# A transformer block on one core: which token sits in which partition of a row transfer

## The chip, the cores and the metric

One core of a Trainium2 chip. The metric is the device time of one execution in microseconds (us), the median of three runs. TensorE is called PE here, VectorE DVE, ScalarE ACT, GpSimd POOL and SyncE SP, as in the profile.

## What is computed

16 sequences of 512 tokens, 256 features, float32, so 8192 tokens. In short:

```python
x = x + layernorm(attention_block(layernorm(x)))
x = x + layernorm(moe(layernorm(x)))
# attention_block(h): xn = layernorm(h) * gamma + beta; q, k, v of 16 heads of width 16
#                     h + softmax(q k^T / 4) v W_out^T + b_out, within each sequence
# moe(h): softmax router over 8 experts, top 2, weights = softmax of the 2 probabilities,
#         sum over the 2 of weight * (silu(h Wg) * (h Wu)) Wd, hidden width 512
```

Attention needs no order of the tokens within a sequence, as long as queries, keys, values and the rows added back are all in the same order. Everything else is computed token by token.

## The kernel before

The program runs in five stages, each a block of instruction streams for the five engines, with a barrier between blocks.

**prepare_weights** loads the first sequence (`xa`, L93), weights and biases on SP's queue, turns the weights, writes filler into the routing table `table_d` (L110, 10 KB in each of 128 partitions), and builds constants on POOL, among them `where` (L152 and L153): for each partition, tile and choice, the row of `pair_d` in which that token's expert output is to land.

**attention** is a software pipeline over the 16 sequences, with work of up to six of them in one round (`body(b)`, b from -2 to 18), and an order of work that is written out by hand (`USES` for PE and its banks, `extras` for ACT and DVE). A sequence is held as 4 tiles of 128 tokens, `[128 partitions, 4, 256]`. PE makes scores twice, once for the row maxima (L659) and once transposed for the exponentials (L666). Query and key stacks go through DRAM and come back, a quarter of the heads at a time, in six loads on SP's queue (`stack`, L418). All transfers of whole sequences are issued by POOL, through the helper `rows` (L456): the input `xa` (L500), the store of `y` (L549), and later `xp` (L510) and `yp` (L514) for the residual sums, the store of `x2` (L544), and the store of the normed rows in two float16 parts, `xn2_d` (L505, also 1 KB a token). POOL also does small arithmetic, ranks the tokens of each expert (`enter`) and scatters 16-byte entries into the table (L492).

A table entry holds a token's row in `xn2_d`, its weight and its row in `pair_d`. Entries of one expert are in the order of the tiles, and within a tile in that of the partitions.

**route** scales and splits the expert weights (loads on SP's queue, L1030).

**experts** runs 136 tiles of 128 table entries: SP loads the entries (L1187), POOL gathers the rows of `xn2_d` (L1202), PE transposes them (L1231) and runs the three matrix products (L1244 to L1269), ACT and DVE work between them, POOL scatters the weighted result into `pair_d` (L1212). POOL's order is scatter of tile i, then gather of tile i+4. After the first eight tiles' entries SP also issues 12 loads of 512 tokens of `x2` that the last stage needs (`rows_ahead`, L1191). They are called `x_ahead` in the profile.

**finish** takes 16 pieces of 512 tokens: SP loads the two expert outputs of each token from `pair_d` (`f_acc`, L1389, two loads of 512 KB) and, for the last four pieces, `x2` (`f_xs`, L1393). Buffers are three deep. DVE adds the two (L1438) and takes statistics (L1441, L1444), POOL makes the reciprocal root (L1402 to L1406) and adds the residual (L1418), ACT applies the norm (L1458) and issues the store (L1453).

In every row transfer a piece of 512 tokens was seen as

```python
def rows(dram, i):
    return dram[bass.ts(i, 512), :].rearrange("(t p) h -> p t h", p=P)
```

so partition p holds tokens p, 128+p, 256+p and 384+p, four separate rows of 1 KB in DRAM.

Of the kernel before, what the change touches and what calls it, by code (L numbers as in the profile page):

```python
# [13 lines left out]
P = 128  # L14
# [21 lines left out]
def carry(eng, passed):  # L36


    eng.sem_inc(passed, 1)


def clears(T):

    return 1 + -(-(E * region(T) // P) // (5 * P))


def prepare_weights(nc, W, x, w_qkv, b_qkv, w_out, b_out, gamma, beta, xn2_d, table_d, cleared):


    with ExitStack() as ctx:  # L50
        def sb(name, shape, dt=F32):
            return ctx.enter_context(nc.sbuf_tensor(name, shape, dt))
# [28 lines left out]
        T = xn2_d.shape[0] - P  # L81
        rows = table_d.shape[0] // P
# [3 lines left out]
        iota_i = sb("iota_i", [P, 32], I32)  # L86
# [3 lines left out]
        with nc.Block() as block:  # L90
            @block.sync
            def _(sp):
                sp.dma_start(W["xa"][:], x[0].rearrange("(t p) h -> p t h", p=P)).then_inc(W["x_first"], 16)  # L93
                with nc.allow_non_contiguous_dma(reason="bias and gamma columns, once"):
                    sp.dma_start(wq_in[:], w_qkv.rearrange("(t p) h -> p t h", p=P)).then_inc(loaded, 16)
                    sp.dma_start(wo_in[:], w_out.rearrange("(t p) h -> p t h", p=P)).then_inc(loaded, 16)
                    sp.dma_start(beta_rows[:], beta.unsqueeze(0).to_broadcast([P, 256])).then_inc(loaded, 16)
                    sp.dma_start(bo_rows[:], b_out.unsqueeze(0).to_broadcast([P, 256])).then_inc(loaded, 16)
                    sp.dma_start(gamma_col[:], gamma.rearrange("(c p) -> p c", p=P)).then_inc(loaded, 16)
                    sp.dma_start(bq_col[:], b_qkv.rearrange("(c p) -> p c", p=P)).then_inc(loaded, 16)  # L100

                sp.wait_ge(zeros_ready, 1)
                sp.dma_start(xn2_d[T:, :], zeros[:]).then_inc(cleared, 16)
                table = table_d.rearrange("(p r) c -> p (r c)", p=P)
                sp.wait_ge(filler_step, 13)
                for n in range(0, rows, 5 * P):
                    m = min(5 * P, rows - n)
                    sp.dma_start(table[:, 4 * n:4 * (n + m)], filler[:].rearrange("p a q c -> p (a q c)")[:, 0:4 * m]).then_inc(cleared, 16)  # L110
                sp.wait_ge(cleared, 16 * clears(T))

            @block.gpsimd
            def _(pool):
                nc.gpsimd.memset(filler[:], 0).then_inc(filler_step, 1)
                pool.wait_ge(filler_step, 1)
                for n in range(5):
                    nc.gpsimd.iota(filler[:, n, :, 0], pattern=[[1, P]], base=T, channel_multiplier=0).then_inc(filler_step, 1)
                    pool.wait_ge(filler_step, n + 2)


                nc.gpsimd.iota(filler[:, :, :, 2], pattern=[[P, 5], [1, P]], base=0, channel_multiplier=rows).then_inc(filler_step, 1)
                pool.wait_ge(filler_step, 7)
                nc.gpsimd.iota(dest_base[:], pattern=[[0, 1]], base=0, channel_multiplier=1).then_inc(filler_step, 1)
                pool.wait_ge(filler_step, 8)
                nc.gpsimd.memset(W["ident"][:], 0.0).then_inc(ident0, 1)
                pool.wait_ge(ident0, 1)
                nc.gpsimd.affine_select(out=W["ident"][:], in_=W["ident"][:], compare_op=ALU.not_equal, fill=1.0,
                                        base=0, pattern=[[-1, P]], channel_multiplier=1).then_inc(ident_ready, 1)

                n = 0

                def step(ins):
                    nonlocal n
                    n += 1
                    ins.then_inc(router_const, 1)
                    pool.wait_ge(router_const, n)
                step(nc.gpsimd.memset(W["before"][:], 1.0))

                step(nc.gpsimd.affine_select(out=W["before"][:], in_=W["before"][:], compare_op=ALU.is_gt, fill=0.0,  # L140
                                             base=0, pattern=[[1, P]], channel_multiplier=-1))
                step(nc.gpsimd.memset(W["ones"][:], 1.0))
                step(nc.gpsimd.memset(W["block"][:], 512.0))
                step(nc.gpsimd.memset(W["pay"][:], 0))
                step(nc.gpsimd.iota(iota_i[:, 0:32], pattern=[[0, 4], [-1, E]], base=E, channel_multiplier=0))
                step(nc.gpsimd.tensor_copy(W["first"][:].rearrange("p t e -> p (t e)"), iota_i[:, 0:32]))
                step(nc.gpsimd.iota(iota_i[:, 0:E], pattern=[[region(T), E]], base=0, channel_multiplier=0))
                step(nc.gpsimd.tensor_copy(W["place"][:], iota_i[:, 0:E]))

                for k in range(KE):  # L150
                    for c in range(2):
                        step(nc.gpsimd.iota(iota_i[:, 0:4], pattern=[[P, 4]], base=c * k * T - 512, channel_multiplier=1))  # L152
                        step(nc.gpsimd.tensor_copy(W["where"][:, :, k, c], iota_i[:, 0:4]))  # L153


                nc.gpsimd.memset(W["v_aug"][:], 0.0).then_inc(ones_done, 1)
                nc.gpsimd.memset(W["k_st"][0:KR].bitcast(F32), 0.0).then_inc(ones_done, 1)
                nc.gpsimd.memset(W["neg_half"][:], -0.5).then_inc(ones_done, 1)
                pool.wait_ge(ones_done, 3)
                nc.gpsimd.memset(W["v_aug"][:, :, :, HD:HD + 1], 1.0).then_inc(ones_done, 1)  # L160
                pool.wait_ge(ones_done, 4)
# [110 lines left out]
def attention(nc, W, x, y_d, x2_d, xn2_d, table_d, qk_d, mt_d, router, w_src, w_max, cleared):  # L272
# [6 lines left out]
    with ExitStack() as ctx:  # L279
# [7 lines left out]
        xa = W["xa"]  # L287
# [106 lines left out]
        with nc.Block() as block:  # L394
            @block.sync
            def _(sp):
                sp.dma_start(wr[:], router.rearrange("(c p) e -> p c e", p=P)).then_inc(wr_in, 16)

                def write_qk(i, c):

                    wait(sp, free["qk"], 4 * i + 2 * c + 2)
                    carry(sp, sp_passed)
                    wait(sp, stack_in[2 * c], 96 * i)
                    wait(sp, stack_in[2 * c + 1], 96 * i)
                    for part, src in enumerate((qk_hi, qk_lo)):
                        for k in range(2):
                            sp.dma_start(qk_d[2 * k + part, c * P:(c + 1) * P, :], src[:, 2 * c + k, :].bitcast(F32)).then_inc(qk_w[c], 16)
# [39 lines left out]
            def _(pool):  # L447
# [6 lines left out]
                    wait(pool, rstd[k], steps * i + first + 2)  # L454

                def rows(dram, i):  # L456
                    return dram[bass.ts(i, 512), :].rearrange("(t p) h -> p t h", p=P)

                number = [0]

# [521 lines left out]
def region(T):  # L982


    return -(-(T // P + E) // 16) * 16 * P
# [139 lines left out]
def experts(nc, R, table_d, xn2_d, pair_d, x2_d, T):  # L1125
# [5 lines left out]
    with ExitStack() as ctx:  # L1131
        def sb(name, shape, dt=F32):
            return ctx.enter_context(nc.sbuf_tensor("e_" + name, shape, dt))
# [8 lines left out]
        h = sb("h", [P, 2, F])  # L1142
# [18 lines left out]
        def wait(eng, s, value):  # L1161
            if not (isinstance(value, int) and value <= 0):
                eng.wait_ge(s, value)

        def steps(eng, body, once=None):

            for k in range(U):
                body(k, k, 0)
            if once:
                once()  # L1170
            with eng.Fori(1, NTL // U - 1) as o:
                for k in range(U):
                    body(o * U + k, k, o)
            for k in range(U):
                body(NTL - U + k, k, NTL // U - 1)
# [4 lines left out]
        with nc.Block() as block:  # L1180
            @block.sync
            def _(sp):
                def body(i, k, o):

                    off = sp.value_load(R["tile_off"][0:1, bass.ds(i, 1)], min_val=0, max_val=E * RT - P)
                    wait(sp, stored[k % 4], 16 * (2 * o + k // 4 - 1))
                    sp.dma_start(pair[:, k, :], table_d[bass.ds(off, P), :]).then_inc(pair_in[k], 16)  # L1187
                def rows_ahead():

                    for n in range(ahead(T)):  # L1190
                        sp.dma_start(R["x2_ahead"][:, n], x2_d[n * 512:(n + 1) * 512, :].rearrange("(t p) h -> p t h", p=P)).then_inc(R["x2_ahead_in"], 16)  # L1191

                steps(sp, body, rows_ahead)

# [159 lines left out]
def ahead(T):  # L1354

    return min(T // 512, 12)


def finish(nc, R, pair_d, x2_d, out, T):
# [3 lines left out]
    with ExitStack() as ctx:  # L1363
# [13 lines left out]
        normed, summed = sem("normed"), sem("summed")  # L1377

        def rows(dram, i):
            return dram[i * 512:(i + 1) * 512, :].rearrange("(t p) h -> p t h", p=P)  # L1380

        with nc.Block() as block:  # L1382
            @block.sync
# [151 lines left out]
```

## Time and profile before

| | |
|---|---|
| median of 3 runs | 2395.62 us |
| lowest and highest run | 2390.79 and 2398.06 us |
| span of the profiled execution | 2387.5 us (its own time is not listed beside it; the median run lies 8.1 us above this span) |
| PE / DVE / ACT / POOL busy | 79% / 61% / 47% / 33% of the span |
| attention, from 26 to 1505 us | with the barrier behind it |
| experts, from 1556 to 2293 us | |
| finish, from 2293 to the end | 94.7 us |

The page's 40 slices show the stages: PE is busy for nine tenths in attention and again in experts, and idle at both ends and in the middle. The DMA engines are full at the start, where the weights are split, at the start of experts, and in finish. The time of a stage is the distance between its first and last instruction; in a row of waits, the time is how long the engine named first sat idle, and the one behind the arrow is what ended that.

### The profile page before, as it was taken

The numbers are of one execution on the slowest core, as the hardware profiler recorded it, in microseconds if no ns is written. First come the engines' busy times: TensorE is split into PE (matmuls) and PEld (weight loads), VectorE is DVE, ScalarE is ACT, GpSimd is POOL, SyncE is SP. The second block draws the span as 40 slices with busy tenths as digits, with TensorE's granted clock in tenths as the row PEclk, the third lists the DMA queues.
The fourth block names the chain that finished last, engine by engine and source line by source line (L and its number), as shares of the span: only waits on it lengthen the run. The fifth ranks groups of instructions, "written<-read, shape, count | busy, mean of one in ns | idle before, by whom it ended". The sixth has DMA issues, their size and how long they took to land. (4 is left out here: it accounts for less than half of the span.)

```text
span 2387.5 us, 41643 instructions
## 1 busy us (share of the span) xinstructions
PE 1887.3 (79%) x11191; PEld 1124.4 (47%) x11192; DVE 1460.8 (61%) x3045; ACT 1129.0 (47%) x2067; POOL 794.0 (33%) x1093
## 2 busy tenths in 40 slices
PE   2877898999899999999898962069989899888920
PEld 1434455555555555555555531045555555555510
DVE  5666877877787878777777732634444344434366
ACT  2344555655565556556555540434444444444423
POOL 5010121332343233223322336023333333333348
PEclk9888989988998999899989885589999999999965
DMA  6365454545544453445444310641111111111167
GB/s 181 69 175 102 111 116 97 131 79 109 112 116 77 111 124 96 98 94 127 88 108 99 82 36 19 211 143 50 53 49 51 51 49 53 49 53 49 52 206 262
DMA packets 157396, 234.90 MB, mean 98 GB/s; under 512 B 42128, under 2 KB 87056, under 8 KB 157072
## 3 DMA queue, kind: packets, MB, share of 16 engines
q1 hardware_dynamic: 109472, 127.35, 24.8%
q0 software_dynamic: 30832, 85.75, 11.5%
q10 hardware_dynamic: 17024, 20.97, 2.7%
q8 instruction: 32, 0.52, 0.1%
q14 instruction: 36, 0.29, 0.0%
HBM read 146.31 MB, written 87.69 MB: 98 GB/s over the span
## 5 line engine op out<-in xcount | busy, mean ns | idle before, releaser
L936 DVE TENSOR_REDUCE a_mx<-sm 128x1 f32<-128x512 f32 x1024 | 686.6, 684 | 297.5 <-PE sm L659 292.7
L757 ACT ACTIVATE a_probs<-stp 128x512 f32<-128x512 f32 x1024 | 576.9, 597 | 592.7 <-PE stp L666 588.7
L659 PE MATMUL sm<-k_st,q_st 96*128 96x512 f32 x1024 | 490.6, 482 | 103.7 <-DMA k_st<-qk_d 76.0
L666 PE MATMUL stp<-q_st,k_st 98*128 98x512 f32 x1024 | 430.6, 422 | 5.0 <-DMA q_st<-mt_d 3.5
L659 PEld LDWEIGHTS sm<-k_st,q_st 96*128 96x128 f32 x1024 | 208.1, 203 | 423.3 <-issue 184.6
L638 PE MATMUL cacc<-a_probs,v_aug 128*32 128x512 f32 x2048 | 302.4, 665 | 43.7 <-ACT a_ctx_t L700 42.7
L1212 POOL DMA_INDIRECT pair_d<-e_yw,e_pair x136 | 134.2, 987 | 415.6 <-ACT e_yw L1310 293.5
L1349 DVE COPY e_h_t<-ps_h 128x1024 f16<-128x1024 f16 x136 | 94.1, 692 | 243.9 <-PE ps_h L1254 243.9
L666 PEld LDWEIGHTS stp<-q_st,k_st 98*128 98x128 f32 x1024 | 207.9, 204 | 39.4 <-ACT a_probs L757 11.2
L1316 ACT ACTIVATE e_h_s<-e_h 128x512 f16<-128x512 f32 x136 | 85.6, 629 | 253.8 <-DVE e_h L1343 253.8
L451 POOL TENSOR_SCALAR a_rs<-a_st 128x4 f32<-128x4 f32 x48 | 11.0, 229 | 523.8 <-DVE a_st L774 523.8
L1202 POOL DMA_INDIRECT e_xg<-xn_d,e_pair x136 | 131.4, 966 | 98.7 <-DMA e_pair<-table_d 53.8
L1343 DVE SCALAR_TENSOR_TENSOR e_h<-ps_u,u_scale,e_sg 128x512 f32<-128x512 f32 x136 | 102.1, 751 | 95.3 <-PE ps_u L1246 95.3
L1231 PE MATMUL ps_x<-e_ident,e_xg 128*128 128x128 f16 x544 | 54.0, 222 | 130.1 <-DMA e_xg<-xn_d,e_pair 125.2
L1346 DVE TENSOR_TENSOR e_h_s<-e_h,e_h_s 128x512 f16<-128x512 f32 x136 | 94.2, 693 | 95.8 <-ACT e_h_s L1316 95.8
L1267 PE MATMUL ps_y<-we_hi,e_h_t 128*128 x544 | 148.3, 273 | 0.9 <-DVE e_h_t L1349 0.9
L1268 PE MATMUL ps_y<-we_hi,e_h_t 128*128 x544 | 148.3, 273 | 0.0
L1269 PE MATMUL ps_y<-we_lo,e_h_t 128*128 x544 | 148.3, 273 | 0.0
L492 POOL DMA_INDIRECT table_d<-pay,a_row_i x128 | 127.4, 995 | 47.7 <-issue 34.0
L1327 ACT ACTIVATE e_sg<-ps_g,g_scale 128x512 f32<-128x512 f32 x136 | 93.4, 687 | 90.4 <-PE ps_g L1246 90.4
L1305 ACT ACTIVATE e_x_t<-ps_x 128x512 f16<-128x512 f16 x136 | 80.8, 594 | 74.0 <-PE ps_x L1231 74.0
L638 PEld LDWEIGHTS cacc<-a_probs,v_aug 128*32 128x32 f32 x2048 | 43.3, 112 | 148.6 <-ACT a_probs L757 76.8
(222 smaller groups left out, 3404.0 us busy)
## 6 DMA issues: line engine op xcount, KB each, us to landing
q_st<-qk_d SPq DMA_DIRECT2D x192, 128.0 KB, 3.9
k_st<-qk_d SPq DMA_DIRECT2D x192, 128.0 KB, 5.6
qk_d<-a_qk_hi SPq DMA_DIRECT2D x64, 256.0 KB, 2.3
qk_d<-a_qk_lo SPq DMA_DIRECT2D x64, 256.0 KB, 2.7
f_acc<-pair_d SPq DMA_DIRECT2D x32, 512.0 KB, 6.3
y_d<-a_y POOLq DMA_DIRECT2D x16, 512.0 KB, 4.7
a_xp<-in_L_attn_hidden_states POOLq DMA_DIRECT2D x16, 512.0 KB, 5.5
a_yp<-y_d POOLq DMA_DIRECT2D x16, 512.0 KB, 6.2
```

Source lines behind the costliest of these rows:

```text
L492: pool.indirect_dma_start(table_d, bass.IndirectOffsetOnAxis(ap=row_i[:, t, k:k + 1], axis=0), pay[:, t, k, :], None).then_inc(entered, 16)
L638: last = te.matmul(cacc[32 * h:32 * h + 32, :], v_aug[:, jq, HG * gq + h, :], probs[:, jq % 2, h, :], start=(jq == 0), stop=(jq == 3), ski ...
L659: te.matmul(sm[r % 2][:], q_st[0:KR, ga, j, r * P:(r + 1) * P], k_st[0:KR, ga, j, :], start=True, stop=True).then_inc(sm_full, 1)
L666: te.matmul(stp[r % 2][:], k_st[0:KM, g, r, j * P:(j + 1) * P], q_st[0:KM, g, r, :], start=True, stop=True).then_inc(st_full, 1)
L757: sc.activation(probs[:, j % 2, r, :], stp[r % 2][:], ACT.Exp, scale=HD ** -0.5).then_inc(exp_done, 1)
L936: ve.reduce_max(mx[:, ga % 2, 4 * j + r:4 * j + r + 1], sm[r % 2][:], AX_X).then_inc(max_done[r % 2], 1)
L1202: pool.indirect_dma_start(xg[:, k % 4, :], None, xn2_d, bass.IndirectOffsetOnAxis(ap=pair[:, k, 0:1], axis=0)).then_inc(x_in[k % 4], 16)
L1212: pool.indirect_dma_start(pair_d, bass.IndirectOffsetOnAxis(ap=pair[:, k, 2:3], axis=0), yw[:, k % 4, :], None).then_inc(stored[k % 4], 16)
L1267: te.matmul(out, hh_, weight("hi", e, 2, cols), start=(c == 0), stop=False)
L1268: te.matmul(out, hl_, weight("hi", e, 2, cols), start=False, stop=False)
L1269: last = te.matmul(out, hh_, weight("lo", e, 2, cols), start=False, stop=(c == 3))
L1343: ve.scalar_tensor_tensor(out=h[:, k % 2, :], in0=ps_u[k % 2][:], scalar=R["u_scale"][:], in1=sg[:, k % 2, :], op0=ALU.mult, op1=ALU.mult) ...
```

## The change

Every row transfer now puts token 4p+t, not 128t+p, at partition p of tile t. The four rows of a partition are then neighbours in DRAM, one piece of 4 KB. The constants from which `where` is made follow the new order; nothing else changes, and no instruction is added or removed.

```diff
+def by_partition(rows):
+    return rows.rearrange("(p t) h -> p t h", p=P)
...
-                sp.dma_start(W["xa"][:], x[0].rearrange("(t p) h -> p t h", p=P)).then_inc(W["x_first"], 16)
+                sp.dma_start(W["xa"][:], by_partition(x[0])).then_inc(W["x_first"], 16)
...
-                        step(nc.gpsimd.iota(iota_i[:, 0:4], pattern=[[P, 4]], base=c * k * T - 512, channel_multiplier=1))
+                        step(nc.gpsimd.iota(iota_i[:, 0:4], pattern=[[1, 4]], base=c * k * T - 512, channel_multiplier=4))
...
                 def rows(dram, i):
-                    return dram[bass.ts(i, 512), :].rearrange("(t p) h -> p t h", p=P)
+                    return by_partition(dram[bass.ts(i, 512), :])
...
-                        sp.dma_start(R["x2_ahead"][:, n], x2_d[n * 512:(n + 1) * 512, :].rearrange("(t p) h -> p t h", p=P)).then_inc(R["x2_ahead_in"], 16)
+                        sp.dma_start(R["x2_ahead"][:, n], by_partition(x2_d[n * 512:(n + 1) * 512, :])).then_inc(R["x2_ahead_in"], 16)
...
         def rows(dram, i):
-            return dram[i * 512:(i + 1) * 512, :].rearrange("(t p) h -> p t h", p=P)
+            return by_partition(dram[i * 512:(i + 1) * 512, :])
```

## Rows read from the trace of the kernel before

**Rows 1.** Stages by windows: length, busy time of engines, PE's clock, DMA share, GB/s

```profile
120.00:1400.00 1280.00, 1148.77 (x5947) 660.28 (x5944) 960.43 (x2182) 711.71 (x1351) 361.02 (x584) 0.93 0.47 105
...
1600.00:2292.80 692.80, 614.11 (x4707) 385.78 (x4705) 279.62 (x393) 294.69 (x522) 253.90 (x260) 1.00 0.17 50
2292.80:2387.50 94.70, 0.00 (x0) 0.00 (x0) 69.72 (x160) 33.07 (x64) 75.19 (x64) 0.50 0.88 288
```

**Rows 2.** DMA queues of 30 to 40 us: packets, MB, share of 16 engines

```profile
q10 hardware_dynamic: 1014, 1.97, 55.4%
q0 software_dynamic: 288, 1.05, 33.3%
```

**Rows 3.** One round of attention, timeline of POOL, SP and PE, 795 to 810 us

```profile
795.28 2.37 POOL L516 TENSOR_TENSOR a_yp<-a_yp,bo 128x1024 f32<-128x1024 f32 x1 [6.08 <-DMA a_yp<-y_d]
...
800.77 1.26 SPq L418 DMA_DIRECT2D q_st<-qk_d  x3
...
809.01 0.50 PE L659 MATMUL sm<-k_st,q_st 96*128 96x512 f32 x1 [2.98 <-DMA k_st<-qk_d]
```

**Rows 4.** Drain of attention, timeline, 1419 to 1431 us

```profile
1419.16 0.81 POOL L505 DMA_DIRECT2D xn_d<-a_xn_s  x1
...
1420.75 0.76 POOL L514 DMA_DIRECT2D a_yp<-y_d  x1
1428.07 2.33 POOL L516 TENSOR_TENSOR a_yp<-a_yp,bo 128x1024 f32<-128x1024 f32 x1 [6.56 <-DMA a_yp<-y_d]
1430.50 0.69 DVE L821 TENSOR_TENSOR a_a<-misc,a_yp 128x512 f32<-128x512 f32 x1 [14.70 <-POOL a_yp L516]
```

**Rows 5.** Stretches of full DMA, by windows, columns as in rows 1

```profile
27.50:32.50 5.00, 0.00 (x0) 0.00 (x0) 2.94 (x5) 1.39 (x4) 3.74 (x7) 1.00 1.01 383
1570.00:1580.00 10.00, 7.98 (x63) 5.15 (x62) 4.96 (x7) 4.36 (x9) 1.97 (x2) 1.00 1.08 347
```

**Rows 6.** DMA queue of the filler store, 12 to 20 us, columns as in rows 2

```profile
q1 hardware_dynamic: 144, 1.31, 38.7%
```

**Rows 7.** Start of experts, timeline, 1565 to 1585 us

```profile
1565.86 14.35 SPq L1191 DMA_DIRECT2D x_ahead<-x_d  x12
...
1576.77 0.97 POOL L1202 DMA_INDIRECT e_xg<-xn_d,e_pair  x1 [0.30 <-issue]
...
1583.31 0.61 PE L1231 MATMUL ps_x<-e_ident,e_xg 128*128 128x128 f16 x4 [4.61 <-DMA e_xg<-xn_d,e_pair]
1583.71 0.63 PE L1244 MATMUL ps_g<-we_hi,e_x_t 128*128 x1
...
1590.34 0.38 PE L1244 MATMUL ps_g<-we_hi,e_x_t 128*128 x1
```

**Rows 8.** Gathers (tile e_xg) and PE's wait for them, 1600 to 2290 us

```profile
PE ps_x L1231 <- DMA e_xg<-xn_d,e_pair: 63.7, 66, 2.6
...
DMA to landing us min/median/max: 2.6/2.8/3.8
```

**Rows 9.** DVE's adds of the expert outputs in finish, timeline

```profile
2298.25 1.22 DVE L1438 TENSOR_TENSOR f_s<-f_acc 128x1024 f32<-128x1024 f32 x1 [16.20 <-DMA f_acc<-pair_d]
...
2349.03 1.23 DVE L1438 TENSOR_TENSOR f_s<-f_acc 128x1024 f32<-128x1024 f32 x1
...
2353.96 1.23 DVE L1438 TENSOR_TENSOR f_s<-f_acc 128x1024 f32<-128x1024 f32 x1
...
2362.58 1.83 DVE L1438 TENSOR_TENSOR f_s<-f_acc 128x1024 f32<-128x1024 f32 x1 [3.78 <-DMA f_acc<-pair_d]
...
2368.20 1.23 DVE L1438 TENSOR_TENSOR f_s<-f_acc 128x1024 f32<-128x1024 f32 x1 [2.02 <-DMA f_acc<-pair_d]
...
2373.81 1.23 DVE L1438 TENSOR_TENSOR f_s<-f_acc 128x1024 f32<-128x1024 f32 x1 [2.16 <-DMA f_acc<-pair_d]
```

**Rows 10.** Finish by windows, columns as in rows 1

```profile
2300.00:2353.00 53.00, 0.00 (x0) 0.00 (x0) 51.77 (x117) 20.74 (x40) 49.56 (x43) 0.50 0.95 310
...
2360.00:2372.00 12.00, 0.00 (x0) 0.00 (x0) 6.97 (x20) 3.30 (x7) 7.96 (x9) 0.50 1.09 368
```

## The prediction

> **What bounds the kernel now.** I cut the span into stages with the windows view, because an average over stages with different limits says nothing about a transfer [rows 1]. In attention and in experts PE is busy for 1149 of 1280 us and 614 of 693 us, and the DMA engines for 0.47 and 0.17 of the time. There a faster transfer is worth only what some engine waits for it. In finish it is the other way round: no PE, and DMA at 0.88. So the queue view says what a transfer looks like, the waits and the timeline say where one is waited for, and the rest of the work is to price those places. There are four: the drain of attention, the start of experts, and the head and the tail of finish.
>
> Rounds of attention hold most of the row transfers and none of the gain. In a round shown, `yp` has landed at 795.28 (POOL itself waited 6.08 us for it), the stack loads are issued from 800.77, and the one wait of PE for a DMA, 2.98 us at 809.01, is for those stack loads, which do not change [rows 3]. What POOL waits for there is cover: POOL is busy 361 of 1280 us.
>
> **What the change touches.** No instruction is added or removed, so no term for issue. Each transfer of 512 KB keeps its bytes, its queue and its place; its DRAM pieces go from 512 of 1 KB to 128 of 4 KB. First, who is already large? The q0 queue is POOL's. In 30 to 40 us it carries two row transfers, 1.05 MB in 288 packets, 3.6 KB each, while the queue beside it moves its 2 KB pieces one a packet (1.97 MB in 1014) [rows 2]. POOL's transfers thus already travel in packets of about 4 KB made of four rows. The change in packet size falls on the transfers of SP's and ACT's queues: `x_ahead`, `f_acc`, `f_xs` and the output.
>
> **The price of a packet.** A stretch with only 2 KB packets moves 383 GB/s, one with only 1 KB packets (`x_ahead`) 347 GB/s [rows 5]. Over 16 engines that is 85.6 ns for 2 KB and 47.2 ns for 1 KB, so 38.4 ns a KB and 8.8 ns a packet. For 4 KB this gives 162 ns, or 404 GB/s (an estimate from the two rows). The filler store checks it: 128 pieces of 10 KB, 1.31 MB, took 0.387 x 8 us x 16 engines = 49.5 us of engine time, 26.5 GB/s an engine or 423 GB/s for 16 [rows 6], against 417 by the estimate. It also shows that a long piece stays one packet (144 packets in all). I take 404 for loads: a full stretch shrinks by 14%; ends 347 and 423.
>
> The first row here speaks against a rule. The Trainium skill (DMA: Bandwidth & Descriptors, Specifications) puts the minimum transfer for line rate at 512 B; by that 1 KB pieces would gain nothing and the sum below would be 0. The same page (Why small descriptors are slow) puts the overhead at some 3 cycles a packet beside one cycle per 32 bytes; by that four packets of 35 cycles would become one of 131, 6% instead of 14%, and the sum would be about halved.
>
> **The parts.**
>
> 1. *Drain of attention.* POOL issues `xn2`, `xp`, `yp` from 1419.16 on, waits 6.56 us for `yp`, and DVE has waited 14.70 us for POOL [rows 4]; the normalisations, the router and the table scatters of the last sequences queue up behind it, so it counts in full. 1.57 MB land between 1419.16 and 1428.07, 176 GB/s, well below what packets allow, and packets stay as they are. What shrinks is the number of rows a packet is made of. Ends: 0; and, if the bytes went at 404 GB/s (3.9 us) and only the 2.8 us of a small transfer's landing [rows 8] stood beside them, 8.9 - 6.7 = 2.2. I take 1.0, near the middle, as no row shows a POOL transfer of long pieces.
>
> 2. *Start of experts.* 12 loads of `x_ahead` are issued from 1565.86 on. 6.29 MB take 18.1 us at 347 GB/s and 15.6 us at 404. A gather issued at 1576.77, in the middle of it, lets PE start only at 1583.31, after 4.61 us idle; then some nine matrix products run at the lower of PE's two clock levels, 0.63 us long against 0.38 later: at 0.25 each some 2 us more [rows 7]. Landing is 6.5 us here against a median of 2.8 [rows 8]. The gather shares the engines with a load that is faster by 14%, but each packet it waits behind is four times as long. Ends: the wait and the slow clock both go, 6.6 gained; or the gather waits for the end of the burst, about 1582.2 + 2.8 = 1585.0, against 1583.3 now, 1.7 lost. I take 1.0 gained (14% of 6.5).
>
> 3. *Head of finish.* DVE waits for the first pair, which is 1.05 MB: 3.0 us at 347 GB/s, 2.6 at 404. Gain 0.4; the rest of the 16.20 us is the end of experts [rows 9]. Ends 0 and 0.5.
>
> 4. *Body of finish.* POOL is busy 49.6 of 53 us and paces it [rows 10]: adds follow each other 4.93 us apart, 2349.03 to 2353.96 [rows 9]. A faster DMA gains nothing. The 12 residual loads are there already, so DMA moves 1.57 MB a piece, 4.5 us at 347: just covered.
>
> 5. *Tail of finish.* The last four pieces load `x2` too, 2.1 MB a piece, and DVE waits: the adds stand at 2353.96, 2362.58, 2368.20 and 2373.81 [rows 9]. In between 4.72 MB of loads and 1.57 MB of stores move, 17.1 us at the 368 GB/s of that stretch [rows 10], 15.6 at 404, 14.9 at 423. Gain 1.5. Ends: 0, and POOL's pace: 3 x 4.93 = 14.8 in place of 19.85, 5.1. Behind the last add comes a fixed chain, and then one store of 512 KB: 0.2.
>
> Prologue: the load of `xa` is first in SP's queue but the stage ends with POOL's constants; 0. Table, gather and scatter: same number, same size, rows in another order; 0, with a rival below.
>
> Sum: 1.0 + 1.0 + 0.4 + 1.5 + 0.2 = 4.1. Against the profiled execution: span 2387.5 to 2383.4. The median of the runs is 8.1 above that span, and the gain carries over: 2395.6 to **2391.5 us**, -0.17%. About 0.3% (7.2 us) is what a measurement of this kernel can tell from no change; the runs of before themselves span 7.3 us. By its own ends this case reaches from 2387 to 2395.
>
> **Rivals.**
>
> A. *More goes than the packets.* The gather comes through the burst in time and PE keeps its clock (6.6), the tail falls to POOL's pace (5.1), the drain gives 2.2, plus 0.6: 14.5, so 2381.1. For it: the tail's loads miss POOL's pace by only 0.7 us in two of three gaps; the drain's 176 GB/s is far from the packets' limit, so rows within a packet may cost by themselves. Against: the filler's 423 GB/s caps the tail at 2.2. 22%, including halfway outcomes beyond -7.2.
>
> B. *Nothing changes*, because a 4 KB piece is cut up again in the queue or 1 KB is already at rate: 2395.6. Against it are the 2 KB stretch and the filler's packets. 13%.
>
> C. *Slower through the order of routed rows.* Entries of an expert follow the tiles, so neighbours in a gather now sit 16 tokens apart and not 4 on average, and a run of some 32 entries shares token mod 4. PE waits for gathers 66 times, 63.7 us in all, 0.97 each [rows 8]. These waits are fully exposed, and any change of the landing time counts 66 times. The row spreads from 2.6 to its median of 2.8 (and once or more to 3.8), so half of that spread, 0.1, costs 6.6: 2398. It is slower by over 0.3% from 0.17 us on (4.1 + 7.2 = 11.3 over 66); with 0.2 us it would be 2404.7. The same mechanism could gain. Against: the rows of before are scattered too, and still land within 0.2 of each other for at least half of the tiles. 11%, of which 8 over the bound. The 1.7 us of part 2 cannot reach it alone.
>
> Forecast: 54%. Faster by over 0.3% is A and a sliver of the forecast: 0.27. Slower by over 0.3% is C: 0.10. Within: 0.63. The range 2380 to 2400 takes in A's centre, B, the mild half of C and the 3.7 us by which runs differ from their median.
>
> **What would show it.** The pages' packet count of SP's and ACT's queues falls, q0's stays. Full stretches read near 400 GB/s, at `x_ahead` and in the tail. The adds of finish stay 4.93 us apart and the last three gaps shrink to 5 to 8 us. The drain's wait for `yp` falls by about 1. PE's wait in the burst decides between the forecast and A. Landing of gathers stays 2.8; if it moves, C or its mirror is at work and parts 1 to 5 are not what decides. I would be wrong in kind if a round of attention changed its length, as none of its waits is priced here.

## The result: 0.4% slower, and the profile after

Over 20 runs of each on the same chips, the changed kernel takes 2402.81 us in the median (2388.99 to 2409.44), the kernel before 2390.68 us (2378.07 to 2402.25). The ratio is 1.0040, with a 95% interval of 1.0026 to 1.0054: slower by 0.4%, about 10 us. The profiled execution has a span of 2398.0 us against 2387.5; its own time is 2399.49 us.

First the stages, cut at the same instructions in both traces: the fifth and the sixteenth store of `y` by POOL, the first constant of route, the first gather, the first load of `f_acc`. All in us.

| stage | before | after | difference |
|---|---|---|---|
| start, to the fifth store of `y` (349.5 in a second profile of before) | 354.5 | 350.9 | -3.6 |
| eleven rounds of attention | 897.5 | 912.2 | +14.7 |
| drain of attention | 253.3 | 251.5 | -1.8 |
| route | 54.5 | 54.4 | -0.1 |
| experts | 733.0 | 736.9 | +3.9 |
| finish | 94.7 | 92.3 | -2.4 |

What was priced came out small and, but for the start of experts, with the right sign. Most of the loss is in the rounds of attention, which were priced at nothing. Of the 14.7 us there 4.8 are the first of the eleven rounds, 83.2 us after and 78.4 before, but 82.8 in a second profile of before. Experts add 3.9 us.

**The rates are as estimated.** The windows view of the kernel after (columns as in [rows 1]), at the start of experts and in the tail of finish:

```profile
1579.00:1589.00 10.00, 8.95 (x68) 5.44 (x66) 4.86 (x8) 4.68 (x9) 1.97 (x2) 1.00 1.02 404
1582.00:1592.00 10.00, 6.67 (x52) 4.36 (x50) 3.80 (x6) 3.17 (x6) 3.67 (x4) 0.99 1.02 412
...
2312.00:2365.00 53.00, 0.00 (x0) 0.00 (x0) 51.85 (x118) 20.74 (x40) 49.33 (x43) 0.50 0.85 309
2372.00:2384.00 12.00, 0.00 (x0) 0.00 (x0) 9.51 (x20) 3.56 (x8) 8.29 (x9) 0.50 1.00 371
```

404 and 412 GB/s stand where 347 stood [rows 5]. In the middle of finish POOL is busy for 49.3 of 53 us, nearly as before [rows 10]. The queues over the whole span, packets, MB and share of 16 engines:

```profile
q1 hardware_dynamic: 90656, 127.35, 24.2%
q0 software_dynamic: 30832, 85.75, 11.0%
q10 hardware_dynamic: 10880, 20.97, 2.5%
```

Before, q1 had 109472 packets, q10 had 17024 and q0 the same 30832, with a share of 11.5%. So the packet count of POOL's queue did not move, and that of the other two fell, as expected.

**POOL issues faster.** The trace's list of POOL's lines, the kernel after: count, then busy us and mean ns of one. Lines are six later than before.

```profile
L550 POOL DMA_DIRECT2D x_d<-a_x x16 | 10.3, 646 | 11.3 <-POOL a_rs L459 11.3
L555 POOL DMA_DIRECT2D y_d<-a_y x16 | 9.2, 574 | 62.4 <-DVE a_y L783 61.6 <-POOL a_r L459 0.7
L511 POOL DMA_DIRECT2D xn_d<-a_xn_s x16 | 9.1, 566 | 153.3 <-DVE a_xn_s L862 153.2
L516 POOL DMA_DIRECT2D a_xp<-in_L_attn_hidden_states x16 | 8.6, 541 | 1.6 <-issue 1.6
L506 POOL DMA_DIRECT2D xa<-in_L_attn_hidden_states x15 | 8.6, 576 | 0.0
L520 POOL DMA_DIRECT2D a_yp<-y_d x16 | 8.5, 534 | 2.8 <-issue 2.7
```

The same lines of before have 847, 786, 791, 764, 800 and 758 ns. The bytes, the packets and the number of instructions are the same; what fell is the number of DRAM pieces, 512 to 128 a transfer. In a round that is 4746 - 3437 ns, 1.3 us less of POOL. The Trainium skill (DMA: Bandwidth & Descriptors, Anatomy of one DMA — SWDGE (gpsimd) path) calls descriptor generation small and says that many descriptors can be emitted before their cost shows. Here it shows: a fall of 0.2 us in 0.8 for each transfer.

**What that moves.** Timeline of the kernel after, POOL, SP and PE, around the 13th load of `xa`:

```profile
944.09 0.98 POOL L498 DMA_INDIRECT table_d<-pay,a_row_i  x1 [0.30 <-issue]
945.07 0.58 POOL L506 DMA_DIRECT2D xa<-in_L_attn_hidden_states  x1
...
944.57 1.24 SPq L424 DMA_DIRECT2D q_st<-qk_d  x3
945.85 1.36 SPq L424 DMA_DIRECT2D k_st<-qk_d  x3
...
954.85 0.49 PE L665 MATMUL sm<-k_st,q_st 96*128 96x512 f32 x1 [0.52 <-DMA k_st<-qk_d]
...
977.61 0.79 PE L665 MATMUL sm<-k_st,q_st 96*128 96x512 f32 x1 [3.16 <-DMA k_st<-qk_d]
```

Once a round SP issues the six stack loads of the last quarter of heads (128 KB each) just as POOL issues the 512 KB load of `xa`. Here `k_st` goes out 0.78 us behind `xa`. The instruction row of `k_st` and the landing row, first for 941 to 951 us, then for 859 to 869 us, where `k_st` goes out at 862.22 and `xa` only at 863.38:

```profile
L424 SPq DMA_DIRECT2D k_st<-qk_d x3: 426/426/426, 945.8 to 946.8; - x3
...
DMA to landing us min/median/max: 6.9/7.1/7.9
...
L424 SPq DMA_DIRECT2D k_st<-qk_d x3: 426/426/427, 862.2 to 863.2; - x3
...
DMA to landing us min/median/max: 4.6/5.1/5.5
```

Behind `xa` the landing takes 7.1 us and PE waits for it (0.52 at 954.85); ahead of `xa` it takes 5.1 and PE does not wait. The second wait of the timeline, 3.16 us, is the one known from [rows 3]; the first is new. I call "phase" the time by which `k_st` follows `xa`; it is negative where `k_st` goes out first. A round is cut from one store of `y` to the next. The last ten of the eleven rounds, with the phase of their `xa`, the new wait and their length (in the first, `k_st` goes out some 7 us ahead of `xa` in both kernels):

| `xa` issued, after | phase | landing, median | new wait of PE | round |
|---|---|---|---|---|
| 451.09 | +0.41 | 6.4 | none | 81.2 |
| 532.25 | -1.25 | 4.5 | none | 81.6 |
| 613.82 | +0.94 | 6.4 | none | 82.8 |
| 696.56 | +1.13 | 7.1 | 0.76 | 84.4 |
| 781.01 | +1.22 | 7.4 | 0.67 | 82.4 |
| 863.38 | -1.16 | 5.1 | none | 81.6 |
| 945.07 | +0.78 | 7.1 | 0.52 | 84.9 |
| 1030.10 | +0.82 | 6.7 | none | 82.7 |
| 1112.66 | -1.25 | 4.9 | none | 81.6 |
| 1194.21 | +1.39 | 7.7 | 1.28 | 85.8 |

In the kernel before the phases of these ten rounds lie from -1.67 to +0.25, the landings from 4.5 to 6.9, no such wait exists, and the rounds last 81.2 to 82.6. The ten together take 10 us less than those of the table.

**Why a wait of 0.5 us costs a round some 2 us.** Most rounds are of three kinds, told apart by PE's mean clock (0.91, 0.97 and 0.90 in before) and by how many matmuls fall between two stores of `y`. Windows of whole rounds, of before:

```profile
760.50:843.10 82.60, 76.41 (x396) 44.30 (x392) 62.87 (x149) 46.69 (x91) 26.86 (x46) 0.91 0.47 103
843.10:924.50 81.40, 73.49 (x403) 42.76 (x396) 63.17 (x150) 47.46 (x93) 26.99 (x46) 0.97 0.48 105
924.50:1006.30 81.80, 75.15 (x387) 44.05 (x389) 62.92 (x148) 45.71 (x88) 26.89 (x46) 0.90 0.48 105
```

and of after:

```profile
596.90:679.70 82.80, 76.49 (x396) 44.40 (x392) 62.97 (x149) 46.75 (x91) 25.51 (x46) 0.91 0.46 103
679.70:764.00 84.30, 76.92 (x396) 45.09 (x392) 62.93 (x149) 46.47 (x90) 25.36 (x45) 0.90 0.46 101
764.00:846.40 82.40, 74.03 (x403) 42.96 (x396) 63.17 (x150) 47.31 (x94) 25.48 (x46) 0.97 0.46 103
846.40:928.00 81.60, 75.14 (x387) 44.27 (x389) 62.68 (x148) 45.62 (x88) 25.43 (x45) 0.91 0.47 105
928.00:1012.90 84.90, 77.52 (x396) 45.45 (x392) 63.03 (x149) 46.54 (x90) 25.42 (x46) 0.90 0.45 101
```

The kind with x396 lasts 82.6 before and 84.3 and 84.9 after where it holds the wait: PE is idle 7.4 us in place of 6.2, and busy 0.5 to 1.1 us more with the same work, at a mean clock of 0.90 against 0.91. The kind with x403 goes from 81.4 to 82.4. The kind with x387 keeps its length, and its phase is the negative one. The order of the kinds changes as well: the cycle of three is broken by two x396 in a row. The four rounds with the wait are 11.1 us above the mean of before (81.59), the other seven together 3.6. The waits themselves add up to 3.2 us; the rest is seen in these windows as idle and busier PE. A part of it goes with PE's clock. The 12 us that hold the end of the known wait of 3 us and what follows it, in the round of 82.6 us of before and in that of 84.3 us of after:

```profile
807.00:819.00 12.00, 9.18 (x43) 4.69 (x43) 7.04 (x16) 5.39 (x10) 2.85 (x6) 0.86 0.55 65
...
726.00:738.00 12.00, 8.39 (x33) 4.24 (x33) 6.29 (x18) 4.36 (x8) 2.94 (x6) 0.72 0.60 72
```

The granted clock has two levels (1.2 and 2.4 GHz, 0.5 and 1.0 in this column). Over 12 us a mean of 0.86 is 3.4 us at the lower one, 0.72 is 6.7 us. The round of 84.9 us has 0.72 there too. But it is not the new wait alone that brings this: five rounds of other profiles last 83.7 to 84.5 us without one, and in one of them, of the kernel before (e13 below), the clock is 0.72 at the same place. No run took the parts apart.

### The profile page after: what moved, and what is told of

Its sections match the earlier page's. It is cut to its first block and busy times, and to the rows that moved or that the text cites. A ratio compares the mean times of both kernels' runs of the same rounds, so it can differ in the third digit from the quotient of the medians.

```text
span 2398.0 us, 41643 instructions
## 1 busy us (share of the span) xinstructions
PE 1892.4 (79%) x11191; PEld 1126.8 (47%) x11192; DVE 1464.9 (61%) x3045; ACT 1128.8 (47%) x2067; POOL 770.3 (32%) x1093
## 3 DMA queue, kind: packets, MB, share of 16 engines
q0 software_dynamic: 30832, 85.75, 11.0%
## 5 line engine op out<-in xcount | busy, mean ns | idle before, releaser
L1333 ACT ACTIVATE e_sg<-ps_g,g_scale 128x512 f32<-128x512 f32 x136 | 93.5, 687 | 90.1 <-PE ps_g L1252 90.1
```

## The experiments

Each kernel was timed beside the kernel before on the same chip; the ratio is against that, with its 95% interval. The theory (P): POOL's shorter issues let `xa` overtake the stack loads. Its rivals: the shape of the transfer itself (S: 4 KB pieces crowd out the small pieces of the stacks), and the new order of addresses in the gathers (G).

**e1: the new order in finish and `x_ahead` only**, attention and table as before.

```diff
-                        sp.dma_start(R["x2_ahead"][:, n], x2_d[n * 512:(n + 1) * 512, :].rearrange("(t p) h -> p t h", p=P)).then_inc(R["x2_ahead_in"], 16)
+                        sp.dma_start(R["x2_ahead"][:, n], by_partition(x2_d[n * 512:(n + 1) * 512, :])).then_inc(R["x2_ahead_in"], 16)
...
-            return dram[i * 512:(i + 1) * 512, :].rearrange("(t p) h -> p t h", p=P)
+            return by_partition(dram[i * 512:(i + 1) * 512, :])
```

> Only the last stage and the x_ahead loads take token 4p+t; attention keeps 128t+p, and since the stages meet in DRAM the result is the same. Theory P (phase: POOL issues its transfers in attention 0.2 us sooner each, so the load of xa now runs ahead of the stack loads of the fourth quarter, which land late, and PE waits): rounds of attention as before (81.6 us mean from the fifth y store to the last), finish 2.4 us shorter (92.3 for 94.7), start of experts up to 3 us longer; total -3 to +1 us. Theory E (the start of experts and the gathers carry the loss): total +3 us or more.

Measured: 2385.67 us, ratio 0.9971 [0.9947, 0.9995]. The rounds last 81.85 us in the mean, experts 732.1 and finish 92.7.

**e2: the reverse**, the changed kernel with these two places back in the old form.

> Only attention takes token 4p+t (with the table's constants); x_ahead and finish keep 128t+p. Theory P: rounds at 82.5 us or more, PE waiting a second time in some of them for k_st (0.5 to 1.3 us at the fourth quarter), total +8 to +14 us, more than the whole change, as finish gives nothing back. Theory E: total within 3 us of before.

Measured: 2399.98 us, ratio 1.0051 [1.0026, 1.0075], rounds 82.61 in the mean, phases up to +1.23, new waits of 2.04, 0.49 and 1.55 us. So what the change does in attention, with the order of the routed rows that comes with it, carries the whole loss. The rest gives back 2.0 to 2.4 us in finish, as was forecast; the interval of e1, 1 to 13 us faster, agrees with that and tells no more.

**e3: the whole change with a POOL operation of 1.0 us in front of the load of `xa`**. With the wait behind it, it holds `xa` back by 1.77 us (938.08 to 939.85 below), somewhat more than the 1.3 us that the change took from POOL in a round.

```diff
+                        nc.gpsimd.tensor_tensor(pause[:], W["ones"][:, 0:4], W["neg_half"][:, 0:4], ALU.pow).then_inc(paused, 1)
+                        wait(pool, paused, i)
                         pool.dma_start(xa[:], rows(x.rearrange("b s h -> (b s) h"), i)).then_inc(x_in, 16)
```

> The whole change, and one small POOL operation of 1.0 us (about 1.3 us with its wait) in front of each load of xa: a POOL that does more work. Theory P: the phase of before is back, k_st issued between 1.7 us before and 0.2 us after xa, the second waits of PE are gone, rounds near 81.7 us, total 8 us or more faster than the changed kernel, and 0 to 6 faster than before. Rival S (shape: pieces of 4 KB take a greater share of the DMA engines from the stack loads, whenever they are issued): rounds stay at 82.9 us, total as the changed kernel, +7 to +13.

Measured: 2386.40 us, ratio 0.9976 [0.9950, 1.0001]. Timeline of POOL and SP in this kernel, and the landing of `k_st` (936 to 946 us):

```profile
938.08 1.05 POOL L507 TENSOR_TENSOR a_pause<-ones,neg_half 128x4 f32<-128x4 f32 x1
939.85 0.64 POOL L509 DMA_DIRECT2D xa<-in_L_attn_hidden_states  x1 [0.72 <-POOL a_pause L507]
...
936.79 1.36 SPq L425 DMA_DIRECT2D k_st<-qk_d  x3
...
DMA to landing us min/median/max: 4.1/4.2/4.8
```

`k_st` now goes out 3.06 us ahead of `xa` and lands in 4.2. In the ten rounds the phases are -3.34 to +0.47, further back than expected, no new wait is left, and the mean round lasts 81.55. More work on POOL made the kernel 16 us faster than the changed one (2402.81 less 2386.40; each against its own partner, 0.64%). That 4 KB pieces do the harm whenever they are issued (S) can't hold beside this, as the pieces are the same.

**e4: the load of `xa` moved behind the issue of `yp`**, some 12 us later and far from the stack loads.

```diff
+                    if not there(b, -1):
+                        load_xa()
...
                         pool.dma_start(yp[:], rows(y_d, i)).then_inc(yp_in, 16)
+                        load_xa()
                         wait(pool, yp_in, 16 * (i + 1))
```

> The whole change, with the load of xa moved in POOL's stream behind the issue of yp, some 10 us later, when the stack loads of the fourth quarter have landed and DVE needs xa only some 10 us later still. Theory P: k_st of the fourth quarter lands in 5.5 us or less in every round, no second wait, rounds 81.5 us or less, total 3 to 8 us below before. Rival S: yp and xp share with it, DVE may wait for xa; rounds at 82.5 or more.

Measured: 2389.75 us, ratio 1.0000 [0.9979, 1.0021]. Better than the change, as P says, with phases of -9.8 to -11.2 and no new wait; but the rounds are 82.32 in the mean, and the gain of 3 to 8 us over before that I had expected is missing. Finish gives its 2.7 us (92.0), experts take 4.7 (737.7), and why the rounds are not at 81.5 is open.

**e5: the kernel before with `xa` issued one scatter sooner**, old pieces of 1 KB. This is P without the change; S forecasts no loss.

```diff
                         for k in range(KE):
-                            pool.indirect_dma_start(table_d, ...)
+                            if (t, k) != (3, KE - 1):
+                                scatter(t, k)
...
                         pool.dma_start(xa[:], rows(x.rearrange("b s h -> (b s) h"), i)).then_inc(x_in, 16)
+                    if there(b, -4):
+                        scatter(3, KE - 1)
```

> The kernel before, 1 KB rows and all, with the load of xa moved one scatter of the table ahead (the eighth scatter of a sequence now follows it), so that it is issued 1.27 us sooner against everything else. The result is the same and so is the number of operations. Theory P (phase): k_st of the fourth quarter is issued 1 to 1.5 us after xa in most rounds, lands in 6.5 us or more, PE waits a second time in some rounds, total +5 to +15 us although nothing is larger or more. Rival S (the 4 KB pieces themselves hold the stack loads back): total within 3 us of before.

Measured: 2398.47 us, ratio 1.0029 [1.0003, 1.0056]. Timeline of POOL, SP and PE, the landing of `k_st` (937 to 947 us), and the window of that round:

```profile
940.91 0.82 POOL L504 DMA_DIRECT2D xa<-in_L_attn_hidden_states  x1
942.04 0.99 POOL L496 DMA_INDIRECT table_d<-pay,a_row_i  x1 [0.30 <-issue]
...
943.06 1.37 SPq L418 DMA_DIRECT2D k_st<-qk_d  x3
...
952.81 0.49 PE L666 MATMUL sm<-k_st,q_st 96*128 96x512 f32 x1 [1.65 <-DMA k_st<-qk_d]
...
DMA to landing us min/median/max: 7.2/7.3/8.7
...
925.00:1011.20 86.20, 78.21 (x400) 45.21 (x392) 63.70 (x149) 46.70 (x90) 26.80 (x46) 0.90 0.46 99
```

With transfers of 1 KB rows, which POOL issues in 0.80 us as before, the same late landing, the same new waits (0.96, 0.20, 0.59 and 1.65 us) and the same long rounds (84.7, 84.9 and 86.2) appear. At phases of 1.28 to 1.36 the landings are 6.9 to 7.7 us here, with pieces of 1 KB, and at 1.13 to 1.39 they are 7.1 to 7.7 in the changed kernel. The phase makes the waits, not the shape: S falls.

**e6: before with the new order in the gathers' addresses only** (iota of choice 0 and the store of `xn2`); **e7: with the new order in `pair_d` only** (iota of choice 1 and the loads of `f_acc`). The `xn2` store of e6 is issued faster too. The edit of e6, that of e7 is its mirror:

```diff
-                        step(nc.gpsimd.iota(iota_i[:, 0:4], pattern=[[P, 4]], base=c * k * T - 512, channel_multiplier=1))
+                        if c == 0:
+                            step(nc.gpsimd.iota(iota_i[:, 0:4], pattern=[[1, 4]], base=c * k * T - 512, channel_multiplier=4))
...
-                        pool.dma_start(rows(xn2_d, i), xn_s[:].rearrange("p t a h -> p t (a h)")).then_inc(xn2_out, 16)
+                        pool.dma_start(by_partition(xn2_d[bass.ts(i, 512), :]), xn_s[:].rearrange("p t a h -> p t (a h)")).then_inc(xn2_out, 16)
```

> The kernel before, but a sequence's rows lie in xn2_d in the order of the change (tile t, partition p at row 4p+t, so the store is of 4 KB pieces), and the table's gather index follows; the destination rows and all else stay. Gathers thus read the addresses that the changed kernel reads. Theory G (gathers of the new addresses take longer): experts 735 to 737 us against 733.0, PE's wait for gathers some 3 to 6 us more than 63.7. Theory N (the order costs nothing, the 3.9 us of the changed kernel are the burst and where a tile happens to fall): 732 to 734. Attention: the one shorter issue lies behind xa in the stream, so rounds stay; total within 4 us of before.

> The kernel before, but expert outputs go to the rows of pair_d in the order of the change, and f_acc is loaded in 4 KB pieces from them; x2, xs and the output stay at 1 KB, gathers stay. Theory W (scatters of the new addresses are slower): landing of scatters above 2.4 us, experts 735 or more. Theory N: experts 732 to 734. Finish: two of the three streams of its tail are in 4 KB pieces, 93 to 94 us for 94.7. Total -3 to +1 us.

Measured: e6 2397.63 us, ratio 1.0014 [0.9990, 1.0039], rounds 82.63, experts 736.4; e7 2385.20 us, ratio 0.9975 [0.9951, 0.9998], rounds 81.27, experts 732.2. The order in `pair_d` costs nothing. The rounds of e6 did not stay as I had expected: its phases reach +1.33, with two new waits (0.26 and 0.47 us), though one issue in six is faster; but 82.6 is also what a second profile of before shows (e13). e6's experts speak for G, and e9 and e10 test it.

**e8: e3 with a shorter operation** (`ALU.mult` for `ALU.pow`).

> As e3, with a small operation of 0.2 us (0.3 to 0.5 with its wait) in front of xa in place of the one of 1.0: the dose. Theory P: the phase moves back by about 0.4 us, a part of the way, fewer second waits; total between the changed kernel (+10) and e3 (-3 to -6), some 0 to +8. Rival S: as the changed kernel.

Measured: 2393.58 us, ratio 0.9989 [0.9961, 1.0017]: between the change and e3, as P says, rounds 81.88. The phases are -2.24 to +0.23, further back than the 0.4 us that I had expected.

**e9: the whole change with the old order of the `xn2` rows**, so that the gathers' addresses are those of before; **e10: e9 with the pause of e3**.

> The whole change, except that xn2_d keeps its old layout (its store is of 1 KB pieces again, the token at partition p of tile t at row 128t+p) and the gather index follows, so gathers read the addresses of the kernel before. Theory G: experts 732 to 733.5 us instead of 736.9, with PE's wait for gathers back at 64. Theory N: 736 or more. Attention: the phase of xa is as in the changed kernel, so rounds of 82.5 to 83; total +3 to +9 over before, some 4 below the changed kernel.

> e9 with the 1.0 us operation in front of xa of e3: both losses undone, all gains kept. If P and G are the two causes and add up: rounds 81.6, experts 732 to 733.5, finish 92.5, total 5 to 9 us below before and some 4 below e3. If the experts' part of e3 (736.8) was chance: as e3.

Measured: e9 2407.73 us, ratio 1.0058 [1.0032, 1.0084]; e10 2389.47 us, ratio 0.9965 [0.9942, 0.9989]. e9 is slower than I had expected (+3 to +9 us), with six new waits of 0.78 to 2.07 us. The pause is worth 18 us here. It is no clean cut: one round of e10 at a phase of -0.03 still has a new wait of 1.20 us, as one of e8 at +0.09 has 0.32 and one of e1 at +0.02 has 0.17. Landings of 6.3 us and more begin near a phase of 0, and what remains is how often a round falls there.

Experts as a whole stay at 738.1 and 736.3 although the addresses are the old ones, which at first sight refutes G. But the stage has two parts. The transposes of its 17th tile, and the first load of `f_acc` that ends it, in before, after, e6 and e9:

```profile
1648.30 0.28 PE L1231 MATMUL ps_x<-e_ident,e_xg 128*128 128x128 f16 x2 [0.34 <-DMA e_xg<-xn_d,e_pair]
2292.84 0.38 SPq L1389 DMA_DIRECT2D f_acc<-pair_d  x1
...
1659.91 0.28 PE L1237 MATMUL ps_x<-e_ident,e_xg 128*128 128x128 f16 x2
2305.68 0.33 SPq L1395 DMA_DIRECT2D f_acc<-pair_d  x1
...
1656.41 0.28 PE L1240 MATMUL ps_x<-e_ident,e_xg 128*128 128x128 f16 x2 [0.19 <-DMA e_xg<-xn_d,e_pair]
2303.40 0.38 SPq L1398 DMA_DIRECT2D f_acc<-pair_d  x1
...
1661.81 0.28 PE L1240 MATMUL ps_x<-e_ident,e_xg 128*128 128x128 f16 x2 [0.25 <-DMA e_xg<-xn_d,e_pair]
2306.47 0.33 SPq L1398 DMA_DIRECT2D f_acc<-pair_d  x1
```

This part takes 644.5 us in before, 645.8 in after, 647.0 in e6 (only the addresses new) and 644.7 in e9 (all new but the addresses). e10 has 644.3. What e9 and e10 lose, they lose ahead of the 17th tile. So G holds, for 1 to 3 us; all profiles are set side by side under what stays open.

**e11: before with the pause; e12: e1 with the pause.** These ask whether the pause helps by itself.

> The kernel before with the same 1.0 us operation in front of xa: is the gain of e3 the pause's own? Theory P says that in the kernel before a second wait of PE almost never stands, so a later xa has little to give: within 3 us of before. If it gains 5 or more, e3 showed only that a pause is good, and not that it undoes a harm of the change.

> e1 (new order in finish and x_ahead only) with the same operation: gains of e1 and of e11 added. By P -3 to -6 us against before, no better than e1 by more than 3.

Measured: e11 2391.23 us, ratio 0.9977 [0.9954, 0.9999]; e12 2389.68 us, ratio 0.9971 [0.9951, 0.9992]. The kernel before gains some 5 us from the pause alone, just more than its interval can tell, and more than the 3 us that I had allowed by P. So of what e3 wins over the change a few us are not the change's, and e3 by itself does not show that the pause undoes a harm of the change. The difference speaks for it: the pause is worth 0.64% in the changed kernel (e3) and 0.93% in e9 (e10), against 0.23% in the kernel before. By the intervals of the runs (an estimate) the first exceeds the last by 0.4% give or take 0.4, the second by 0.7% give or take 0.4. For e12 nothing beyond e1 is seen.

**e13 and e14: the kernel before and the changed one once more**, to see how far one profile differs from the next.

> The kernel before, profiled a second time, for the spread of its stages between executions. If the experts stage belongs to the kernel, it is 733.0 within 1 us again and PE's wait for gathers 64 within 1; if it varies by itself by 2 us or more, no profile of a single execution can put 3 to 4 us of the change there. Rounds of attention: 81.6 within 0.4 us.

> The changed kernel, profiled a second time. If its experts stage belongs to it, 736 to 738 us again; with e13 at 733 that would make it a cost of the change whose mechanism is not the addresses (e9 undid those and stayed at 738). Rounds of attention: 82.5 or more again, with second waits of PE at the fourth quarter.

Measured: e13 2394.10 us, ratio 1.0016 [0.9996, 1.0035]; e14 2403.82 us, ratio 1.0052 [1.0025, 1.0078]. The rounds of before are 81.59 us in the first profile and 82.60 in this one, although I had expected 81.6 within 0.4; those of after are 82.92 and 83.47. In the second profile of before two phases reach +0.84 and +1.25 and two rounds last 84.3 and 83.8, but neither has a new wait, and the round of 84.3 is one with a phase of -0.13. Two profiles of the same kernel thus differ by 1.0 us a round, which is as much as the loss itself: the four profiles bound it only to 0.3 to 1.9 us a round. The timed ratio repeats.

The phases and the ratio, side by side; phases and new waits are of the ten rounds named above:

| kernel | phases, us | rounds with a new wait | rounds, mean | experts | ratio |
|---|---|---|---|---|---|
| before | -1.67 to +0.25 | 0 | 81.59 | 733.0 | |
| before, again (e13) | -1.67 to +1.25 | 0 | 82.60 | 733.5 | 1.0016 |
| before, paused (e11) | -3.52 to -1.42 | 0 | 81.92 | 734.1 | 0.9977 |
| before, `xa` sooner (e5) | -0.46 to +2.15 | 4 | 82.58 | 733.0 | 1.0029 |
| changed | -1.25 to +1.39 | 4 | 82.92 | 736.9 | 1.0040 |
| changed, again (e14) | -1.31 to +1.92 | 5 | 83.47 | 735.7 | 1.0052 |
| changed, attention only (e2) | -1.25 to +1.23 | 3 | 82.61 | 735.5 | 1.0051 |
| changed, paused (e3) | -3.34 to +0.47 | 0 | 81.55 | 736.8 | 0.9976 |

Over all sixteen profiles, 160 rounds, 27 have a new wait, every one of them at a phase of -0.03 or more. These 27 last 84.6 us in the mean, the other 133 81.9. At 2.7 us each, the four or five of the changed kernel come to 11 to 14 us (an estimate), against some 10 measured.

The four fastest versions, e10, e12, e1 and e7, lie 0.25% to 0.35% below before, 6 to 8 us. The runs do not tell them apart. None of the four has the fast issues without a pause: they keep the old transfers in attention, or pause, or both.

## Why the prediction was wrong

The step that failed is the sentence "No instruction is added or removed, so no term for issue", and with it "Rounds of attention hold most of the row transfers and none of the gain". The number of instructions is the same, their time is not: 1.3 us less of POOL in each round. That POOL has slack in a round was right, and is why the gain is worth nothing there. But slack only says that a slower POOL costs little, not that an earlier issue is free. In the trace that was read `k_st` went out between 1.67 us ahead of `xa` and 0.25 us behind it, and the prediction checked which wait of PE a transfer ends, not which transfer lies just beside it. What came in place of that zero: the load of `xa` went out up to 1.39 us ahead of `k_st`, PE waited a second time in four of the ten rounds, for 3.2 us in all, and the ten took 10 us more. The prediction had named this sign: "wrong in kind if a round of attention changed its length". No rival held this case. A had it that rows within a packet may cost by themselves, but only as time to be gained; C, the only slow one, was about gathers.

Step by step:

- *Price of a packet* (404 GB/s estimated for 4 KB pieces): 404 and 412 measured. Right. The rule of 512 B that spoke against it (the Trainium skill, DMA: Bandwidth & Descriptors, Specifications) does not describe these stretches: 347 GB/s at 1 KB, 404 at 4 KB.
- *Packets of POOL's queue are already 4 KB*: right, 30832 before and after. The step from there to "the change in packet size falls on SP's and ACT's queues" was right for the packets and missed what POOL pays to build them.
- *Drain, -1.0*: the wait for `yp` went from 6.56 us to 6.04, three issues from 2.4 to 1.7 in all, 1.2 us together. But in the other profiles the wait is 5.7 to 6.8 us with the old loads of `yp` and 5.4 to 5.9 with the new, so part of that is chance. The stage went from 253.3 to 251.5, but over all profiles it lies between 248.0 and 253.3 with the old transfers and between 248.4 and 252.4 with the new, so the stage can't confirm 1 us.
- *Start of experts, -1.0*: the wait in the burst is 4.00 us against 4.61, and the products behind it still take 0.63 us, so neither rival A nor a late gather came. But from the first gather (1568.82 and 1559.81) to the transposes of the 17th tile it takes 91.1 us against 88.5, so the stretch as a whole lost 2.6. The sign was wrong here.
- *Head of finish, -0.4*: the first `f_acc` lands 3.5 us after its issue against 3.9. Right.
- *Body, 0*: adds 4.93 us apart. Right.
- *Tail, -1.5 and the last store -0.2*: the last three gaps are 7.48, 5.11 and 5.79 us against 8.62, 5.62 and 5.61 [rows 9], 1.5 less in all. Finish as a whole: -2.4 where the terms gave -2.1; the other profiles repeat it, 94.6 or 94.7 with the old transfers there (but 92.8 where only `f_acc` is new, e7) and 92.0 to 93.4 with the new.
- *Gathers, 0, and rival C*: the landing is 2.8 us in the median as before, so C did not come in the size that it was priced at. But the new addresses do cost 1 to 3 us behind the 17th tile (after and e6 against before and e9), so C had the sign right and the term was not 0. PE's wait for gathers went from 63.7 us to 67.2 over a window that begins as far into the stage, and the stage is 3.9 us longer. Of C's 11% the prediction gives 8 as over its bound in one place and 10 in another.

The rows of after behind these points, from the timelines of PE and DVE (the wait in the burst, the three last adds of finish) and the waits and landings of tile `e_xg` for 1609 to 2299 us:

```profile
1592.66 0.61 PE L1237 MATMUL ps_x<-e_ident,e_xg 128*128 128x128 f16 x4 [4.00 <-DMA e_xg<-xn_d,e_pair]
...
2373.42 2.97 DVE L1444 TENSOR_TENSOR f_s<-f_acc 128x1024 f32<-128x1024 f32 x1 [2.64 <-DMA f_acc<-pair_d]
2378.53 1.23 DVE L1444 TENSOR_TENSOR f_s<-f_acc 128x1024 f32<-128x1024 f32 x1 [0.38 <-DMA f_acc<-pair_d]
2384.32 1.23 DVE L1444 TENSOR_TENSOR f_s<-f_acc 128x1024 f32<-128x1024 f32 x1 [0.95 <-DMA f_acc<-pair_d]
...
PE ps_x L1237 <- DMA e_xg<-xn_d,e_pair: 67.2, 67, 2.6
...
DMA to landing us min/median/max: 2.6/2.8/4.0
```

**What stays open.** How the gathers' addresses cost time. Behind the 17th tile experts last 643.7 to 644.7 us in eight of the nine profiles with the old addresses and 645.8 to 647.9 in the seven with the new. The ninth (e12, 646.8) has PE for 14.8 us at its lower clock there, where the others have 3.8 to 5.2; but three of the new ones have 14 to 15 as well (e4, e6, e14), so a part of the difference may be the clock's. The gathers land in the same 2.8 us in the median. In the mean of the 116 behind the first twenty it is 2.79 to 2.80 us with the new addresses and 2.76 to 2.79 with the old: 0.02 us each between the two groups' means, some 2 us in all (an estimate), but the groups touch.

Ahead of the 17th tile the stage takes 88.2 to 89.7 us in the nine profiles without both the new order in attention and the new `x_ahead`, and 88.6 to 93.5 in the seven with both. These overlap, and which of the parts does it, and how, no run shows. Open too is why a round with a new wait of 0.5 us ends 2 us later, beyond what the windows show of PE and its clock, and why some rounds without one are as long.

## What to carry to other kernels

When a change alters the shape of a transfer that POOL issues, price the issue by the number of DRAM pieces, and then ask of every issue that comes sooner which loads of another queue are sent within some two microseconds of it and who waits for those. A stage in which every engine has slack is not safe from a faster part: look at the landing time of the small urgent loads, not at the one that was made faster. If two transfers meet, hold the one back that nobody waits for. And compare more than one profile of each kernel, part by part, before a stage's total is put down to a cause.

## What the hardware showed that I had not expected

- POOL's issue of a 512 KB transfer takes 0.76 to 0.85 us with 512 rows of 1 KB in DRAM and 0.53 to 0.65 us with 128 pieces of 4 KB, though both leave in the same number of packets.
- A 128 KB load over 16 partitions lands in 4.2 to 5.1 us in the median when it is issued over 1 us ahead of a 512 KB load from POOL's queue, and in 6.2 to 7.7 us when it is issued 0.4 to 1.4 us behind it (rows of after and e3). That the two run on the same 16 engines and interleave is what the Trainium skill says too (DMA: Bandwidth & Descriptors, Issuing engines are not separate DMA queues); the 2 us are this case's.
- Adding 1.0 us of work to POOL in every round made the changed kernel 16 us faster.
